# A graph layer with summed neighbours: every third tile in two fp32r parts, column numbers in PSUM

## What was changed

In every third tile (12 of 35) ScalarE makes the upper fp32r part of norm times rows, VectorE makes a 0/1 `onehot` and the lower part, and TensorE multiplies both parts by `onehot` in fp32r. The other tiles stay in plain fp32, with a ring of 7 spreads in place of 10. The two parts of W lie side by side, so that one matmul of 512 columns with `a_hi` replaces two of 256; the two halves of its sum are added by VectorE. The column numbers that VectorE compares with are copied to PSUM once. ScalarE, no longer VectorE, converts a block's edges from integers.

```diff
-    RING = 10
+    RING = 7
+    HALVES = 4
+    SPLIT = tuple(t for t in range(CT) if t % 3 == 1)
+        iota = ps_i[:, 0:WMAX]
...
+            dve.tensor_copy(iota, col_iota[:, :]).then_inc(columns_made, 1)
...
-            def split_edges(b):
-                wait(dve, edges_in, b, 64, 64)
-                wait(dve, edges_turned, b, 1, 0)
-                dve.tensor_copy(raw_f[:, :, :], raw[:, 0:3, :]).then_inc(edges_converted, 1)
+            def convert_edges(b):
+                wait(act, edges_in, b, 64, 64)
+                wait(act, edges_turned, b, 1, 0)
+                act.activation(raw_f[:, :, :], raw[:, 0:3, :], ACT.Copy).then_inc(edges_converted, 1)
...
+                        if t in SPLIT:
+                            half_free(dve, b, t)
+                            slot = half_slot(t)
+                            dve.tensor_scalar(onehot[:, slot, 0:width], iota[:, 0:width], key[:, b[1] % 2, t:t + 1],
+                                              None, ALU.is_equal).then_inc(split_parts_made, 1)
+                            wait(dve, upper_made, b, NS, SPLIT.index(t) + 1)
+                            dve.scalar_tensor_tensor(out=lo[:, slot, :], in0=rows[:, rows_slot(b, t), :],
+                                                     scalar=meta[:, b[1] % 2, 3, t:t + 1],
+                                                     in1=hi[:, slot, :].bitcast(F32), op0=ALU.mult,
+                                                     op1=ALU.subtract).then_inc(split_parts_made, 1)
+                        else:
+                            dve.tensor_scalar(spread[:, ring_slot(b, t), 0:width], iota[:, 0:width],
+                                              key[:, b[1] % 2, t:t + 1], meta[:, b[1] % 2, 3, t:t + 1],
+                                              ALU.is_equal, ALU.mult).then_inc(spreads_made, 1)
...
+                        if t in SPLIT:
+                                wait(act, rows_in[t], b, 16, 16)
+                            half_free(act, b, t)
+                            act.activation(hi[:, half_slot(t), :], rows[:, rows_slot(b, t), :], ACT.Copy,
+                                           scale=meta[:, b[1] % 2, 3, t:t + 1]).then_inc(upper_made, 1)
...
-                terms = ((a_hi, w_hi), (a_hi, w_lo), (a_lo, w_hi))
...
+                pe.matmul(zk, a_hi[:, ak, h, r, :], w_parts[:, r, h, :, :].rearrange("p a f -> p (a f)"),
+                          start=n == 0, stop=False, skip_group_check=True)
+                ins = pe.matmul(zk[:, 0:F], a_lo[:, ak, h, r, :], w_parts[:, r, h, 0, :],
+                                start=False, stop=n == KH * R - 1, skip_group_check=True)
...
-                dve.tensor_tensor(z[:, :], xr[:, :], ps_z[:, b[1] % 2, 0:F], ALU.add).then_inc(residual_added, 1)
+                dve.tensor_tensor(z_own[:, :], xr[:, :], ps_z[:, b[1] % 2, 0:F], ALU.add).then_inc(upper_added, 1)
+                dve.tensor_tensor(z[:, :], z_own[:, :], ps_z[:, b[1] % 2, F:2 * F], ALU.add).then_inc(residual_added, 1)
```

More of the change, by code:

```diff
@@ L92, in build @@
     TAIL = 2 * CE
-    FIRST_AT, TOTAL_AT, HITS_AT = 64, 256, 300
+    FIRST_AT, TOTAL_AT, HITS_AT = 64, 160, 192
     PAD_DST = 1 << 19
@@ L114, in build @@
     OPTIONAL = (CT - 2, CT - 1)
+    SPLIT = tuple(t for t in range(CT) if t % 3 == 1)
+    NS = len(SPLIT)
+    assert NS % HALVES == 0 and CT % ROWS == 0
     CONFIRM = 3
@@ L189, in build @@
         rows = sb("rows", [P, ROWS, F])
+        hi = sb("hi", [P, HALVES, F], F32R)
+        lo = sb("lo", [P, HALVES, F], F32R)
+        onehot = sb("onehot", [P, HALVES, WMAX], F32R)
         spread = sb("spread", [P, RING, WMAX])
@@ L193, in build @@
         z = sb("z", [P, F])
+        z_own = sb("z_own", [P, F])
         z_stat = sb("z_stat", [P, 6])
@@ L201, in build @@
         w_raw = sb("w_raw", [P, 2, KH, F])
-        w_hi = sbf("w_hi", [P, R, KH, F], F32R)
-        w_lo = sbf("w_lo", [P, R, KH, F], F32R)
+        w_parts = sbf("w_parts", [P, R, KH, 2, F], F32R)
         a_hi = sbf("a_hi", [P, 2, KH, R, SB], F32R)
@@ L237, in build @@
         ps_m = ctx.enter_context(nc.psum_tensor("ps_m", [P, 512], F32))
-        ps_f = ctx.enter_context(nc.psum_tensor("ps_f", [P, 512], F32))
+        ps_i = ctx.enter_context(nc.psum_tensor("ps_i", [P, 512], F32))
         ps_z = ctx.enter_context(nc.psum_tensor("ps_z", [P, 2, 512], F32))
+        ps_f = ps_m[:, 256:512]
+        iota = ps_i[:, 0:WMAX]
         ps_t = ps_m[:, 0:KH * P].rearrange("p (k e) -> p k e", k=KH)
@@ L287, in build @@
         keys_made = sem("keys_made")
+        upper_made = sem("upper_made")
+        split_parts_made = sem("split_parts_made")
         spreads_made = sem("spreads_made")
@@ L293, in build @@
         residual_added = sem("residual_added")
+        upper_added = sem("upper_added")
         variance_steps = sem("variance_steps")
@@ L347, in ring_slot, with half_slot, half_free @@
             return (b[1] * CT + t) % RING
+        def half_slot(t):
+            return SPLIT.index(t) % HALVES
+        def half_free(eng, b, t):
+            n = SPLIT.index(t)
+            if n >= HALVES:
+                wait(eng, tiles_summed, b, CT, SPLIT[n - HALVES] + 1)
+            else:
+                wait(eng, tiles_summed, b, CT, SPLIT[n - HALVES + NS] + 1 - CT)
         def fast_sync(sp):
@@ L582, in normalise @@
                 wait(dve, own_rows_in, b, 16, -16)
-                dve.tensor_tensor(z[:, :], xr[:, :], ps_z[:, b[1] % 2, 0:F], ALU.add).then_inc(residual_added, 1)
+                dve.tensor_tensor(z_own[:, :], xr[:, :], ps_z[:, b[1] % 2, 0:F], ALU.add).then_inc(upper_added, 1)
+                wait(dve, upper_added, b, 1, -1)
+                dve.tensor_tensor(z[:, :], z_own[:, :], ps_z[:, b[1] % 2, F:2 * F], ALU.add).then_inc(residual_added, 1)
                 wait(dve, residual_added, b, 1, -1)
@@ L610, in tile_block @@
                     if sums:
-                        slot = ring_slot(b, t)
                         if not products and t in WEIGHTS_AT:
@@ L615, in tile_block @@
                             dve.wait_ge(w_upper_made, n + 1)
[L616 to L619, removed]
+                            dve.tensor_tensor(w_parts[:, n, :, 1, :], w_raw[:, n % 2, :, :],
+                                              w_parts[:, n, :, 0, :].bitcast(F32), ALU.subtract).then_inc(w_lower_made, 1)
                         if t == prepare(b)[3]:
@@ L626, in tile_block @@
                         first, end = WIN[t]
[L628 to L631, removed]
+                        width = (end - first) * R
+                        if t in SPLIT:
[8 more added lines that the diff above has]
+                                                     op1=ALU.subtract).then_inc(split_parts_made, 1)
+                        else:
+                            wait(dve, tiles_summed, b, CT, t + 1 - RING)
+                            dve.tensor_scalar(spread[:, ring_slot(b, t), 0:width], iota[:, 0:width],
+                                              key[:, b[1] % 2, t:t + 1], meta[:, b[1] % 2, 3, t:t + 1],
+                                              ALU.is_equal, ALU.mult).then_inc(spreads_made, 1)
                     for g in range(GROUPS):
@@ L645, in fast_vector @@
             dve.memset(eps_col[:, :], EPS).then_inc(columns_made, 1)
-            split_edges((None, 0))
             dve.wait_ge(window_bases_made, len(runs([first for first, _ in WIN])) + 1)
@@ L650, in fast_vector @@
             dve.wait_ge(constants_made, 6)
+            dve.tensor_copy(iota, col_iota[:, :]).then_inc(columns_made, 1)
             keys((None, 0))
+            dve.wait_ge(columns_made, 3)
             seek_samples()
@@ L680, in copy_edges @@
                 wait(act, edges_turned, b, 1, 1)
-                wait(act, spreads_made, b, CT, -CT)
+                wait(act, split_parts_made, b, 2 * NS, -2 * NS)
+                wait(act, spreads_made, b, CT - NS, NS - CT)
                 act.activation(meta[:, k, :, :], ps_m[:, 0:4 * CT].rearrange("p (a t) -> p a t", a=4),
@@ L705, in tile_block @@
                             act.wait_ge(weights_in[n % 2], 16 * (n // 2 + 1))
-                            act.activation(w_hi[:, n, :, :], w_raw[:, n % 2, :, :], ACT.Copy).then_inc(
+                            act.activation(w_parts[:, n, :, 0, :], w_raw[:, n % 2, :, :], ACT.Copy).then_inc(
                                 w_upper_made, 1)
+                        if t == prepare(b)[0]:
+                            next_edges(convert_edges, b)
                         if t == prepare(b)[2]:
                             next_edges(copy_edges, b)
+                        if t in SPLIT:
+                            if t in OPTIONAL:
+                                wait(act, optional_rows_in, b, 1, 1)
+                            else:
+                                wait(act, rows_in[t], b, 16, 16)
+                            half_free(act, b, t)
+                            if t == SPLIT[0]:
```

(38 more changed lines are left out.)

## The program it belongs to

```python
transformed = jnp.einsum('ni,rio->rno', h, weight)
msg = transformed[rel_type, src] * norm
out = jax.ops.segment_sum(msg, dst, num_segments=h.shape[0])
x = _layernorm(x + out, axis=-1)
```

## Baseline

| what | before |
|---|---|
| median of 3 runs | 2238.31 us (2236.66 to 2240.6) |
| profiled execution | 2238.23 us |
| its span | 2236.5 us, granted clock 0.996 |
| TensorE busy | 2183.0 us (98%) |
| GpSimd busy | 1702.0 us (76%) |
| VectorE busy | 1009.1 us (45%) |
| ScalarE busy | 254.4 us (11%) |

### Profiler output for the unedited kernel

The page is one execution under the profiler, slowest core; times in us unless marked ns, Lnnn a source line. Parts: engine busy times, 40 slices in busy tenths (PEclk is TensorE's granted clock), DMA queues, the critical chain, the costliest instruction groups (busy, mean ns, idle before and its releaser), DMA issues.

```text
span 2236.5 us, 42381 instructions
## 1 busy us (share of the span) xinstructions
PE 2183.0 (98%) x13835; PEld 1968.4 (88%) x13835; DVE 1009.1 (45%) x2868; ACT 254.4 (11%) x509; POOL 1702.0 (76%) x1667
## 2 busy tenths in 40 slices
PE   7999999999999999999999999999999999999998
PEld 5889989898989888888888898888889898899887
DVE  6444444444444444444444444444444444444442
ACT  2111111111111111111111111110011101110110
POOL 7777777777777777777777777777777777777773
PEclk9999999999999999999999999999999999999999
DMA  5333333333333333333333333333333333333332
GB/s 165 100 113 106 104 104 110 103 103 104 110 104 103 104 110 105 103 104 110 104 105 102 110 104 104 103 112 105 104 103 110 105 104 102 110 105 104 102 109 61
DMA packets 106949, 237.02 MB, mean 106 GB/s; under 512 B 30580, under 2 KB 54176, under 8 KB 106926
## 3 DMA queue, kind: packets, MB, share of 16 engines
q0 software_dynamic: 79056, 215.91, 33.5%
q1 hardware_dynamic: 27870, 20.81, 3.1%
HBM read 230.13 MB, written 6.62 MB: 106 GB/s over the span
## 4 chain that ended last, share of the span: by engine, by line
PE 84%; POOL 7%; DMA 4%; issue 4%; DVE 2%; ACT 0%; POOLq 0%; DVEq 0%; SPq 0%
PE ps_a L810 61%; PE ps_z L778 22%; POOL rows L447 7%; DMA rows<-in_x,idx 4%; DVE spread L629 1%; PE ps_m L761 0%; PE ps_f L749 0%; ACT a_hi L695 0%; DVE z_stat L585 0%; DVE z L583 0%; ACT z_std L721 0%; POOLq L486 0%; DVE key L556 0%; DVE a_lo L603 0%; DVE z_mv L588 0%
## 5 line engine op out<-in xcount | busy, mean ns | idle before, releaser
L447 POOL DMA_INDIRECT rows<-in_x,idx x1646 | 1698.7, 1032 | 505.8 <-issue 472.1
L810 PE MATMUL ps_a<-spread,rows 128*128 128x192 f32 (+4 forms) x8820 | 1815.1, 340 | 37.5 <-DMA rows<-in_x,idx 23.1
L810 PEld LDWEIGHTS ps_a<-spread,rows 128*128 128x128 f32 x8820 | 1349.3, 191 | 157.3 <-issue 41.5
L603 DVE TENSOR_TENSOR a_lo<-ps_a,a_hi 128x512 fp32r<-128x512 f32 x392 | 252.6, 686 | 1037.4 <-ACT a_hi L695 1037.4
L778 PE MATMUL ps_z<-w_hi,a_hi 128*128 128x256 f32 x1568 | 679.1, 433 | 1.6 <-DVE a_lo L603 1.6
L629 DVE TENSOR_SCALAR spread<-col_iota,key,meta 128x256 f32<-128x256 f32 (+4 forms) x1715 | 617.1, 418 | 33.2 <-PE ps_a L810 32.4
L778 PE MATMUL ps_z<-w_hi,a_lo 128*128 128x256 f32 x1568 | 443.3, 283 | 0.0
L778 PE MATMUL ps_z<-w_lo,a_hi 128*128 128x256 f32 x1568 | 441.3, 281 | 0.0
L695 ACT ACTIVATE a_hi<-ps_a 128x512 fp32r<-128x512 f32 x392 | 213.1, 595 | 1670.3 <-PE ps_a L810 1670.3
L778 PEld LDWEIGHTS ps_z<-w_hi,a_hi 128*128 128x128 f32 x1568 | 298.7, 190 | 39.6 <-DVE a_lo L603 1.8
L778 PEld LDWEIGHTS ps_z<-w_lo,a_hi 128*128 128x128 f32 x1568 | 298.6, 190 | 37.8
(11 more groups left out here) (52 smaller groups left out, 144.3 us busy)
## 6 DMA issues: line engine op xcount, KB each, us to landing
rows<-in_x,idx POOLq DMA_INDIRECT x1646, 2.8
xr<-in_x SPq DMA_DIRECT2D x48, 128.0 KB
out<-z_out SPq DMA_DIRECT2D x48, 128.0 KB
w_raw<-in_L_gnn_weight SPq DMA_DIRECT2D x16, 256.0 KB, 2.9
raw<-in_src SPq DMA_DIRECT2D x48, 17.5 KB
raw<-in_dst SPq DMA_DIRECT2D x48, 17.5 KB
raw<-in_edge_type SPq DMA_DIRECT2D x48, 17.5 KB
raw<-in_edge_weight SPq DMA_DIRECT2D x48, 17.5 KB
```

The lines of the kernel that those rows point to most:

```text
L447: pool.indirect_dma_start(rows[:, rows_slot(b, t), :], None, x, bass.IndirectOffsetOnAxis(ap=idx[:, b[1] % 2, t:t + 1], axis=0), bounds_ch ...
L603: dve.tensor_tensor(a_lo[:, b[1] % 2, h, :, at_g], ps_a[:, g % OPEN, h, :].rearrange("p (n r) -> p r n", r=R), a_hi[:, b[1] % 2, h, :, at_ ...
L810: ins = pe.matmul(ps_a[:, g % OPEN, h, (begin - g * GN) * R:(stop - g * GN) * R], rows[:, rows_slot(b, t), h * P:(h + 1) * P], spread[:, s ...
```

## Timing with the edit

New time over old: 0.9831, so faster.

The changed kernel takes 2201.1 us (2197.85 to 2202.0), against 2238.55 us in the runs of before beside it: a ratio of 0.9831, interval 0.982 to 0.9841. The profiled execution's span is 2198.8 us, 37.7 us shorter than before.

What follows compares the result with a forecast made beforehand. GpSimd's 1646 gathers were taken to bound the kernel: losing 34 ns each takes 56 us off 2238, giving 2182; with 3 us left for remaining SBUF casts, normalisations and the longer first iota, 2185 us, between 2170 and 2215.

Steps and rivals of the forecast that it cites:

- the 56 us of the forecast's sum: GpSimd's gathers: if the excess of mean over median goes, 1646 x 34 ns = 56 us come off 2238 us.
- The step that GpSimd and not TensorE sets the end: GpSimd's 1646 gathers of 1.032 us, with 505.8 us idle, fill 2204.5 us; it hardly ever waits for TensorE's slots.
- The step that TensorE's lighter work buys nothing: Work taken off TensorE becomes slack, since GpSimd adds no instruction and loses none.
- The size given for the lighter work: On TensorE, the twelve split tiles save some 4 us a block, the merged products under 1 us.
- The step that the long gathers come from VectorE's SBUF reads: Long gathers lie under VectorE's one-input SBUF-to-SBUF work; one of 1.68 us overlaps the edge cast and a run of spreads.
- The step that failed is a term of the sum: 3 us left for remaining SBUF casts, normalisations and the longer first iota; the new lower part was given no cost.
- The harmless form: VectorE work on two tensors from SBUF, like a lower part of W, costs a gather of 1.00 us nothing.
- The forecast's strongest way to the other side: VectorE waits in order, a_lo comes late, TensorE stalls, rows are freed late: 2 us a block, about 2280 us; slower: 0.05.

## Afterwards

### Why the prediction was right, and where its size was off

The main cause: the time is set by GpSimd, which issues 1646 gathers one behind another, and a gather becomes longer when VectorE works on SBUF in certain forms beside it. The change made the mean gather 1.008 us instead of 1.032, which takes 39.2 us from GpSimd's busy time and 37.4 us from the kernel. With VectorE's reads changed (column numbers in PSUM, edge conversion on ScalarE; the layout of W and of small PSUM buffers also as in the changed kernel) and TensorE's work as it was, the kernel took 2186.17 us: that part alone is worth over 50 us, and the gathers' busy time fell by 53.1 us (1698.7 to 1645.6), close to the 56 us of the forecast's sum.

- *The step that GpSimd and not TensorE sets the end* held, though before the change TensorE was 98% busy and made up 84% of the chain of waits. With its old work, and VectorE's reads changed, TensorE finished in 2186 us, 99% busy. A chain passes through a busy engine that is just being fed in time; whether it binds is seen by taking work off another one.
- *The step that TensorE's lighter work buys nothing* held, and was too kind to it. With VectorE's reads changed, putting the split tiles and merged products in made the kernel slower by 14.9 us (2186.17 to 2201.1). With VectorE's reads as before, they made it faster by 18.1 us (2239.58 to 2221.45), but the gathers' busy time fell by 18.6 us with it, so that this too is gather time and not TensorE's. The size given for the lighter work, some 4 us a block from the split tiles, rested on a wrong reading: the 1.02 us of a plain tile contain the tail of its last pass, and the next matmul after the tile that was read starts 0.67 us behind its start (1014.97 to 1015.64 us). Against the 0.48 us of four fp32r matmuls that is a gain of 0.19 us a tile. TensorE's busy time fell by 132 us in all, 2.7 us a block.
- *The step that the long gathers come from VectorE's SBUF reads* held. With the column numbers read from SBUF again the kernel took 2212.58 us; with the edge cast on VectorE as well, 2221.45 us; with the cast alone, 2198.99 us.
- *The step that failed is a term of the sum:* the prediction left 3 us for what would still collide, and held the split tiles' new lower part, which reads two tensors from SBUF, to be harmless. It costs 14.3 us. With one of its two inputs from PSUM, and nothing else changed, the kernel took 2186.81 us, almost the 2185 us forecast. The range held the time.

The lines of the kernel before that the first two steps are judged by, the shares of its chain and the first matmul after that plain tile:

```profile
PE 84%; POOL 7%; DMA 4%; issue 4%; DVE 2%; ACT 0%; POOLq 0%; DVEq 0%; SPq 0%
...
1015.64 0.47 PE L778 MATMUL ps_z<-w_hi,a_hi 128*128 128x256 f32 x1
```

The harmless form was read from one case: a lower part of W that lay across a gather of 1.00 us, but began 0.28 us after that gather had started. The kernel before had the other case too, in its timelines of VectorE and of GpSimd near 47.5 us:

```profile
47.51 0.67 DVE L616 TENSOR_TENSOR w_lo<-w_raw,w_hi 128x512 fp32r<-128x512 f32 x1
...
47.77 1.29 POOL L447 DMA_INDIRECT rows<-in_x,idx  x1 [0.30 <-issue]
```

Here the gather starts while the two-input operation runs, and is 0.29 us longer than the usual 1.00. In the changed kernel's trace, the 588 lower parts show the same: where one begins 0.05 us before a gather the gather is 0.29 us longer, 0.15 us before 0.19 us, and 0.5 us before or 0.1 us behind its start nothing. The Trainium skill, "SBUF — State Buffer", section "Who interferes with whom", says that a VectorE instruction with two SBUF inputs contends with a GpSimd instruction that reads SBUF. This trace agrees (a gather takes its indices, `idx`, from SBUF, and is 0.29 us longer), and shows in addition that a gather is exposed to such an operation only at its start.

The edge cast, an operation with one input, is another matter. Of the 49 gathers before that met a cast, 41 were long, by up to 1.00 us, and 37 of these ended 0.85 to 0.87 us after the cast's recorded end, though the cast began 0.47 to 0.75 us after the gather's start. One of them, in the timelines of GpSimd and of VectorE:

```profile
144.28 1.75 POOL L447 DMA_INDIRECT rows<-in_x,idx  x1 [0.30 <-issue]
...
143.80 1.11 DVE L629 TENSOR_SCALAR spread<-col_iota,key,meta 128x192 f32<-128x192 f32 x4
144.82 0.34 DVE L543 CAST raw_f<-raw 35x384 f32<-35x384 int32 x1
145.09 0.99 DVE L629 TENSOR_SCALAR spread<-col_iota,key,meta 128x192 f32<-128x192 f32 x3
```

The forecast's strongest way to the other side, VectorE waiting in order for rows and upper parts and so stalling TensorE, did happen (41.9 us of TensorE's time waiting for lower parts, 57.7 us for spreads), and cost nothing: no gather waited for a slot for more than 0.3 us, and in the kernel of 2186.81 us, with one input of the lower part from PSUM, the same stalls were there (39.0 and 56.7 us).

What stays open: why a gather is held until an edge cast of 0.35 us ends when the cast stands in a run of spreads from SBUF, and hardly ever when the spreads read from PSUM (8.9 us against none). Why the split tiles and merged products, with VectorE's reads as before, take 18.6 us off the gathers was not isolated either: the long gathers that met a cast took 8.0 us more than 0.998 us each would have, against 32.6 us before. Nor was either of the two changed reads tried by itself in the kernel before, so how the 53 us divide between them is not shown.

### What to carry to other kernels

Where one engine issues gathers back to back, compare the mean of a gather with its median: the difference times the count is an estimate of what other engines cost it, here 56 us of 2238, of which 53.1 us went when VectorE's reads were changed and TensorE's work was not. Judge an operation beside it by many overlaps sorted by when it begins, not by one that happens to look harmless. Before lightening the engine with the highest busy share, ask whether anything waits for it.

### What was not expected of the hardware

Splitting a plain fp32 tile into two fp32r parts gains little where the pieces are narrow. In the changed kernel four fp32r matmuls of 256 columns start 0.12 us apart (0.48 us for a tile, against 0.67 us for a plain one before), but where the tile's columns fall into two groups of 128, it takes eight, in TensorE's timeline:

```profile
1003.32 0.34 PE L872 MATMUL ps_a<-onehot,hi 128*128 128x128 f32 x2
...
1003.49 0.39 PE L872 MATMUL ps_a<-onehot,lo 128*128 128x128 f32 x2
...
1003.71 0.39 PE L872 MATMUL ps_a<-onehot,hi 128*128 128x128 f32 x2
...
1003.94 0.39 PE L872 MATMUL ps_a<-onehot,lo 128*128 128x128 f32 x2
...
1004.16 0.45 PE L832 MATMUL ps_z<-w_parts,a_hi 128*128 128x512 f32 x1
```

The eight take 0.84 us up to the next product. The eight plain fp32 passes of such a tile before the change took 0.81 us in one case (1018.90 to 1019.71 us) and 0.90 us at the median of 96, so at most 0.06 us is gained. The merged product gains next to nothing either: 0.23 us for 512 columns (1007.70 to 1007.93 us) against two of 0.12.
